# The attention of batches 2 and 3 is put ahead of the gathers of batches 0 and 1

## The chip, the cores and the metric

One core of one Trainium2 chip runs the whole program in one launch. The metric is device time in microseconds (us) from the first to the last instruction. Five engines work side by side, each through its own list of instructions in order: PE (matmuls and transposes; PEld is its weight load), DVE (VectorE), ACT (ScalarE), POOL (GpSimd) and SP, which here only starts transfers. They wait for one another by semaphores. An engine that waits holds up everything that stands behind the waiting instruction on that engine, and nothing else.

## What is computed

Two layers over x of shape (4 batches, 512 positions, 128 features). Each layer adds a gated cross attention and a gated feed-forward part:

```python
x = x + tanh(g_xattn[0]) * L0_xattn(layernorm(x), ctx)   # 16 heads of 8, 154 keys
x = x + tanh(g_ffn[0])   * L0_ffn(layernorm(x))          # router, top 2 of 8 experts, and a shared one
x = x + tanh(g_xattn[1]) * L1_xattn(ctx, ctx, layernorm(x))
x = x + tanh(g_ffn[1])   * L1_ffn(layernorm(x))          # one matrix, picked by argmax

# L1_xattn: each query and head reads 5 positions that it works out itself
loc_x = mod(ref + off + loc, lens); ix = ((loc_x/(S2-1)*2) * S2 - 1) / 2
sk = 0.5 * ((1-dx) * K[floor(ix)] + dx * K[floor(ix)+1]);  sv = the same of V
out = softmax(q . sk / sqrt(8)) @ sv
```

The layer norm is over the 128 features, so batches do not depend on each other.

## The kernel before, in words

Each batch goes through the same stages, and a stage is cut into pieces. A piece is a name such as `A3.2.1.4`: kind, batch, and up to two further numbers. `ORDER` (L57) is one long list of pieces, `order()` (L1497) reads it, and **each of the five engines walks that list from front to end** and issues its share of every piece. So the list sets the order on all engines at once; there is no other scheduler.

- `K`, `V`, `P`, `T`, `S`, `W`: once at the start. Keys (`K.0` those of batch 0, `K.1` of the others), values, biases, the tables from which layer 1 gathers (`T.b`), the split of the first expert weights (`S`), gate and selection (`W`).
- `A0a`, `A0b`: layer norm of X[b] (`norm`, L1011: statistics on DVE, a power on POOL, `xn` on DVE), transposes, query projection. `A0b` also turns the masks to numbers, splits the queries in three bf16 parts, sends them to DRAM and has SP load them and the keys back into `QAs[b]`, `KAs[b]`. Batches 0, 2 and 3 share one such buffer, batch 1 has its own, inside the memory that the gathers use later (`OHA`). For batches 2 and 3 POOL first clears rows of the shared buffer (L550).
- `A1` (four parts): all scores once, DVE takes the greatest of each row from PSUM. `A2`: these go to DRAM and back as three more rows of `QAs`. `A3` (20 units): scores again, ACT takes exp; every five units `pv` on PE sums. `A4a`, `A4b`: divide. `A5a`, `A5b`: output projection and X update.
- `F0a` to `F0h`: layer norm, router, top 2. `F1.b.e.c`, 40 pieces: PE does `up` of expert e, ACT takes Silu, PE does `down` of expert e-1; DVE weighs and adds it in (`weigh`, L1058). `F2`: X update.
- `G0a` to `G0e`: layer norm, query, positions (`G0c`: 18 instructions on DVE, L1334 to L1362), transposed in `G0d`, to DRAM and back. `G1.b.u`, 20 units: a one-hot on DVE from 512 KB of positions that SP loads, matmuls with the tables, ACT and DVE copy and multiply. `G2a`, `G2b`, `G2c`: softmax over the 5 positions and the weighted sum, nearly all on DVE. `G3a` to `G3d`: output projection, layer norm, last matrix, store.
- `Z`: the end of batch 3, in two halves.

All small results of PE go through one PSUM bank (`MISC`), taken in the order of the list; `A1`, `A3` and `G1` share the two banks of `RING`; `down` has two banks (`DOWN`).

In the list before, batch 0 runs alone up to `F0.0`. Then the feed-forward stage of a batch is the frame into which other work is set: `F1.0` holds the attention of batch 1; `F1.1` holds `G0.0`, the gathers `G1.0`, then the attention of batch 2 with `G2.0`; `F1.2` holds `G0.1`, `G1.1`, then the attention of batch 3 with `G2.1`; `F1.3` holds `G1.2`; `G1.3` is left alone.

A norm ends with four instructions on DVE, and PE waits for them:

```python
elif kind == "F0a":
    pe.wait_ge(xn_ready, norm_at["F0a", b] + 1)
    transposes(m, xn)
```

Of the kernel before, what the change touches and what calls it, by code (L numbers as in the profile page):

```python
# [12 lines left out]
B, S, D = 4, 512, 128  # L13
# [45 lines left out]
    A3.0.0.0-4 A3.0.1.0-1 A4a.0.0 T.2.0 A3.0.1.2-3 A4b.0.0 A3.0.1.4 W.0 A3.0.2.0-1 A4a.0.1 A3.0.2.2-3 A4b.0.1
    A3.0.2.4 A3.0.3.0-1 A4a.0.2 A3.0.3.2-3 A4b.0.2 A3.0.3.4 A4a.0.3 A4b.0.3 A5a.0 A5b.0 F0a.0 F0b.0 F0c.0  # L60
    F0g.0 F0h.0 F1.0.0.0-1 F0d.0 F1.0.0.2-3 F1.0.1.0 A0a.1 F1.0.1.1-2 A0b.1 T.2.1 F1.0.1.3 F1.0.2.0-3 F0e.0
    F1.0.3.0-2 A1.1.0-3 A2.1 F1.0.3.3 F1.0.4.0-3 F1.0.5.0 A3.1.0.0-4 A3.1.1.0-1 A4a.1.0 A3.1.1.2-3 A4b.1.0
    A3.1.1.4 A3.1.2.0-1 A4a.1.1 A3.1.2.2-3 A4b.1.1 A3.1.2.4 A3.1.3.0-1 A4a.1.2 A3.1.3.2-3 A4b.1.2 A3.1.3.4
    A4a.1.3 F1.0.5.1 A4b.1.3 F1.0.5.2 A5a.1 F1.0.5.3 F1.0.6.0-3 F1.0.7.0 A5b.1 F1.0.7.1-3 F0a.1 F1.0.8.0-1
    F0b.1 F0c.1 F1.0.8.2-3 F1.0.9.0-2 F0g.1 F1.0.9.3 F2.0 F1.1.0.0-3 F1.1.1.0-1 G0a.0 F1.1.1.2-3 F0h.1 F0d.1
    A0a.2 A0b.2 F1.1.2.0 G0b.0 G0c.0 F1.1.2.1-3 G0d.0 F0e.1 F1.1.3.0-3 F1.1.4.0-3 F1.1.5.0-2 G0e.0 G1.0.0-3
    F1.1.5.3 G1.0.4 F1.1.6.0-1 G1.0.5 F1.1.6.2 G1.0.6 F1.1.6.3 G1.0.7-8 F1.1.7.0-2 G1.0.9-19 A1.2.0-3 A2.2
    G2a.0.0 F1.1.7.3 F1.1.8.0-1 G2b.0.0 G2c.0.0-2 A3.2.0.0 G2c.0.3 A3.2.0.1-4 A3.2.1.0-1 A4a.2.0 A3.2.1.2-3
    A4b.2.0 A3.2.1.4 A3.2.2.0-1 A4a.2.1 A3.2.2.2-3 A4b.2.1 A3.2.2.4 A3.2.3.0 G3a.0 A3.2.3.1 A4a.2.2
    A3.2.3.2-3 G3b.0 A4b.2.2 A3.2.3.4 A4a.2.3 G3c.0 G3d.0 A4b.2.3 A5a.2 A5b.2 F1.1.8.2-3 F0a.2 F1.1.9.0-1  # L70
    F0b.2 F0c.2 F0g.2 F1.1.9.2-3 F2.1 F1.2.0.0-3 F1.2.1.0-1 G0a.1 F1.2.1.2-3 F0h.2 F0d.2 A0a.3 A0b.3 F1.2.2.0
    G0b.1 G0c.1 G0d.1 F1.2.2.1-3 F0e.2 F1.2.3.0-3 F1.2.4.0 G0e.1 F1.2.4.1 G1.1.0-1 F1.2.4.2-3 F1.2.5.0
# [1487 lines left out]
```

## Time and profile before

| | us |
|---|---|
| runs | 820.88, 822.5, 830.18 (median 822.5) |
| profiled execution, span | 827.5 |
| PE busy | 594.3 (72%) |
| DVE busy | 488.1 (59%) |
| ACT busy | 244.6 (30%) |
| POOL busy | 42.7 (5%) |
| DMA, bytes moved | 70.71 MB, mean 85 GB/s |

The profiled execution lies among the three runs. A share over the whole span says little here, since the stages have different limits: the reader should look at PE's idle time stage by stage, at what ended it, and at the granted clock of TensorE, which is 0.86 of full speed over the span.

### The profile page before, as it was taken

Reading aid. Unit: us, or ns where it says so; the run is one execution under the profiler, and the core shown is the slowest. Engines: PE = TensorE matmul, PEld = TensorE weight load, DVE = VectorE, ACT = ScalarE, POOL = GpSimd, SP = SyncE. Lnnn points to the kernel's source line nnn. Section 1 sums busy time; section 2 is a strip of 40 time slices with the busy share of each in tenths; the row PEclk is TensorE's granted clock in tenths of the full one; section 3 lists DMA queues with packets and bytes.
Section 4 is the critical chain, followed back from the end, with each engine's and each line's share of the span. In section 5 each row is a group of like instructions: output and inputs, shape, how many; then the busy total and the mean of one; then the engine's idle time right before and its main releaser. Section 6 shows DMA issues by size and latency. Waiting matters only on the chain.

```text
span 827.5 us, 14660 instructions
## 1 busy us (share of the span) xinstructions
PE 594.3 (72%) x6038; PEld 419.1 (51%) x6038; DVE 488.1 (59%) x1173; ACT 244.6 (30%) x421; POOL 42.7 (5%) x52
## 2 busy tenths in 40 slices
...
GB/s 92 131 248 31 20 2 0 69 1 13 1 1 1 73 190 243 211 1 6 15 7 3 136 208 263 108 6 1 13 0 94 193 248 115 1 159 251 114 135 13
DMA packets 40233, 70.71 MB, mean 85 GB/s; under 512 B 9739, under 2 KB 26492, under 8 KB 39964
## 3 DMA queue, kind: packets, MB, share of 16 engines
...
## 4 chain that ended last, share of the span: by engine, by line
PE 49%; DVE 27%; DMA 9%; issue 6%; ACT 5%; SPq 2%; POOL 1%; POOLq 0%; DVEq 0%; ACTq 0%
PE DOWN L751 12%; PE UP L914 9%; PE RING L950 5%; PE RING L955 3%; DMA OHA<-scratch_positions 3%; DVE nmax L1241 3%; PE MISC L716 2%; PE MISC L725 2%; DVE xn L1026 2%; PE RING L822 2%; DVE OHA L1055 2%; DVE dots L1380 1%; DVE GV L1442 1%; DMA OHA<-scratch_q_parts 1%; PE SUM L738 1%
## 5 line engine op out<-in xcount | busy, mean ns | idle before, releaser
L751 PEld LDWEIGHTS DOWN<-W,hT 128*128 128x128 f32 x1152 | 153.7, 196 | 22.0 <-issue 2.9
L751 PE MATMUL DOWN<-W,hT 128*128 128x128 f32 x1152 | 154.3, 279 | 0.2 <-ACT hT L662 0.2
L662 ACT ACTIVATE hT<-UP,b 128x512 f32<-128x512 f32 x144 | 98.5, 688 | 157.0 <-PE UP L914 156.5
L914 PE MATMUL UP<-xnTf,W 128*128 128x512 f16 x432 | 124.7, 404 | 5.0 <-ACT hT L662 4.6
L950 PE MATMUL RING<-TAB,OHA 128*128 128x32 f16 x2560 | 78.5, 180 | 55.7 <-DVE OHA L1055 34.6
L950 PEld LDWEIGHTS RING<-TAB,OHA 128*128 128x128 f16 x2560 | 74.3, 98 | 63.3 <-DVE OHA L1055 40.8
L689 ACT ACTIVATE GV<-RING 128x256 f32<-128x256 f32 x80 | 30.9, 386 | 150.5 <-PE RING L955 150.5
L1071 DVE SCALAR_TENSOR_TENSOR acc<-DOWN,W,acc 128x128 f32<-128x128 f32 x128 | 36.0, 344 | 59.9 <-PE DOWN L751 53.2
L1055 DVE TENSOR_SCALAR OHA<-OHA,cst 128x2048 f16<-128x2048 bf16 x80 | 59.5, 748 | 13.3 <-DMA OHA<-scratch_positions 12.7
L1241 DVE TENSOR_REDUCE nmax<-RING 128x3 f32<-128x462 f32 (+1 forms) x96 | 53.8, 585 | 15.2 <-PE RING L825 11.2
L914 PEld LDWEIGHTS UP<-xnTf,W 128*128 128x128 f16 x432 | 42.5, 103 | 37.1 <-issue 9.8
L955 PE MATMUL RING<-TAB,OHA 128*128 128x128 f16 x640 | 57.8, 244 | 0.0
L1375 DVE TENSOR_TENSOR prod<-RING,Qx 128x256 f32<-128x256 f32 x60 | 25.4, 423 | 54.0 <-ACT GV L689 53.7
L516 POOL TENSOR_TENSOR rstd<-ve,mhalf 128x4 f32<-128x4 f32 x15 | 15.1, 1009 | 714.3 <-DVE ve L1023 714.3
L955 PEld LDWEIGHTS RING<-TAB,OHA 128*128 128x128 f16 x640 | 43.6, 109 | 0.0
L627 ACT ACTIVATE PT<-RING 128x512 f32<-128x512 f32 x54 | 30.9, 601 | 32.4 <-PE SUM L738 15.6
L716 PE MATMUL MISC<-cst,xn 128*128 128x128 f32 x60 | 12.7, 350 | 36.5 <-DVE xn L1026 36.5
L822 PE MATMUL RING<-mb,identb 128*128 128x462 bf16 (+1 forms) x72 | 27.2, 377 | 14.6 <-DVE nmax L1241 12.2
L1026 DVE TENSOR_SCALAR xn<-X,mv,rstd 128x128 f32<-128x128 f32 x60 | 23.0, 559 | 17.0 <-POOL rstd L516 17.0
L847 PE MATMUL RING<-mbM,identb 128*128 128x512 bf16 x48 | 19.9, 415 | 13.8 <-DMA QAf<-scratch_max_parts 7.9
L716 PEld LDWEIGHTS MISC<-cst,xn 128*128 128x128 f32 x60 | 8.7, 176 | 40.4 <-DVE xn L1026 28.0
L1269 DVE RECIPROCAL rden<-MISC 128x16 f32<-128x16 f32 x16 | 4.1, 258 | 40.9 <-PE MISC L864 40.9
...
## 6 DMA issues: line engine op xcount, KB each, us to landing
...
```

The costliest lines, as they stand in the source:

```text
L627: act.activation(PTs[i % PS], RING[:, i % 2, :], ACT.Exp).then_inc(p_ready, 1)
L662: act.activation(hT[:, i % HS, :], UP[:, i % 2, :], ACT.Silu, bias=b1[:, e, c:c + 1], scale=1.0 / W1SCALE).then_inc(h_ready, 1)
L716: last = pe.transpose(MISC[0:width, t * 128:(t + 1) * 128], src[:, t, :], ident)
L751: last = pe.matmul(DOWN[:, n % 2, t * 128:(t + 1) * 128], hT[:, (k + c) % HS, t * 128:(t + 1) * 128], W2[:, e, c, :], start=(c == 0), stop ...
L822: pe.matmul(o, identb[:], mb[:, t, :].unsqueeze(1).broadcast_to((128, n, S2)), start=True, stop=False)
L914: last = pe.matmul(UP[:, i % 2, :], W1[:, pw, e, c * 128:(c + 1) * 128], xnTf[:, b % 2, px], start=(n == 0), stop=(n == 2))
L950: pe.matmul(o[:, t, j, :], OHM[:, i % RINGS, j, t * 128:(t + 1) * 128], TAB[:, b, 0, part, quad * NQ + j, :], start=((j, t, part) == (0, 0 ...
L955: last = pe.matmul(o[:, t], OHR[:, (b * NQ + quad) % 2, n, t * 128:(t + 1) * 128], TAB[:, b, 1, part, quad * NQ:(quad + 1) * NQ, :], start ...
L1026: last = dve.tensor_scalar(xn[:, t, :], X[:, b, t, :], mv[:, t, 0:1], rstd[:, t:t + 1], ALU.subtract, ALU.mult)
L1055: dve.tensor_scalar(OHM[:, i % RINGS], JBM[:, i % RINGS], cst[:, C_K0:C_K0 + 1], None, ALU.is_equal).then_inc(oh_ready, 1)
L1071: last = dve.scalar_tensor_tensor(out=acc[:, t, :], in0=o, scalar=W9[:, b % 2, t, e:e + 1], in1=acc[:, t, :], op0=ALU.mult, op1=ALU.add)
L1241: dve.tensor_reduce(nmax[:, h:h + n, t], RING[:, i % 2, 0:n * S2].rearrange("p (h k) -> p h k", h=n), AX.X, ALU.max, negate=True).then_inc ...
```

## The change

The computation and the number of matmuls, reductions and transfers stay the same. The list is new, and semaphores that counted loads over all batches are split by batch, so that loads of batch 2 can be issued before batch 1 has used its own:

```diff
-    K.0 A0a.0 A0b.0 P.0 K.1 V.0 A1.0.0-1 T.0.0 T.3.0 A1.0.2 T.1.0 T.0.1 A1.0.3 T.3.1 S.0 A2.0 T.1.1 S.1-2
+    K.0 A0a.0 A0b.0 V.0 A1.0.0-2 P.0 K.1 A1.0.3 S.0 T.0.0 T.3.0 T.1.0 T.0.1 S.1 T.3.1 A2.0 T.1.1 T.2.0 S.2 A3.0.0.0-4
...
+        k0_out = sem("k0_out")
-        kparts_in = sem("kparts_in")
+        kparts_in = [sem(f"kparts_in_{b}") for b in range(B)]
-        qa_in = sem("qa_in")
+        qa_in = [sem(f"qa_in_{b}") for b in range(B)]
...
-                        pe.wait_ge(qa_in, 16 * len(RUNS) * (b + 1))
+                        pe.wait_ge(qa_in[b], 16 * len(RUNS))
-                        pe.wait_ge(kparts_in, 16 * len(SLOT_K) * (b + 1))
+                        pe.wait_ge(kparts_in[b], 16 * len(SLOT_K))
...
-                        act.wait_ge(kparts_out, 64)
+                        act.wait_ge(k0_out, 16)
+                        act.wait_ge(kparts_out, 48)
```

In the new list `A0a.2`, `A0b.2` stand in `F1.0`; `A1.2` to `A5.2` stand in the end of `F1.0` and in `F1.1`, ahead of `G1.0`; `A0a.3`, `A0b.3` stand in `F1.1`; `A1.3` to `A5.3` stand in the first half of `F1.2`, ahead of `G1.1`. `G2.0` and `G2.1`, which lay beside the attention of batches 2 and 3, now close `F1.1` and `F1.2`. `G3.1` goes from `F1.2` to `F1.3`. At the end, `G3c.2` and `G3d.2` stand behind the last `G2c.3`. Line numbers after the list are one higher in the changed kernel.

**First place: PE at the end of the attention of batch 1.** Before, `A5b.1` (pick, then Wo) and the transposes of `F0a.1` (xn):

```order
L722 MATMUL MISC<-bparts,pick 128x512
L725 MATMUL MISC<-Wo,xnT 128x128 x4
L914 MATMUL UP<-xnTf,W 128x512 x3
L751 MATMUL DOWN<-W,hT 128x128 x4
L914 MATMUL UP<-xnTf,W 128x512 x3
L751 MATMUL DOWN<-W,hT 128x128 x4
L914 MATMUL UP<-xnTf,W 128x512 x3
L751 MATMUL DOWN<-W,hT 128x128 x4
L716 MATMUL MISC<-cst,xn 128x128 x4
```

With the change, the same two pieces on PE, from the last transposes of `A4b.1` on:

```order
L865 MATMUL MISC<-cst,OT 128x128 x4
L752 MATMUL DOWN<-W,hT 128x128 x4
L717 MATMUL MISC<-cst,cx 128x128 x4
L723 MATMUL MISC<-bparts,pick 128x512
L726 MATMUL MISC<-Wo,xnT 128x128 x4
L717 MATMUL MISC<-cst,xn 128x128 x4
L752 MATMUL DOWN<-W,hT 128x128 x4
L882 MATMUL MISC<-xnT,Wr 32x512
```

The three feed-forward pieces that stood between the two are gone from there.

**Second place: DVE at the end of `F1.2`.** Before, the sum `G2c.1` (GV) had the divisions of `A4b.3` (rden, cx) beside it, and the norm of the last matrix of batch 1 (BN_STATS) behind it:

```order
L1442 TENSOR_TENSOR GV<-GV,pos 128x2048 x2
L1447 TENSOR_TENSOR GV<-GV 128x2048
L1442 TENSOR_TENSOR GV<-GV,pos 128x1024
L1269 RECIPROCAL rden<-MISC 128x16
L1270 TENSOR_TENSOR cx<-MISC,rden 128x4x32
L1447 TENSOR_TENSOR GV<-GV 128x1024 x2
L1461 TENSOR_TENSOR Qx<-GV 128x512
L1071 SCALAR_TENSOR_TENSOR acc<-DOWN,W,acc 128x128 x4
L1035 SCALAR_TENSOR_TENSOR X<-MISC,tg,X 128x512
```

With the change, the same sum on DVE, and behind it the norm of `F0a.3`:

```order
L1443 TENSOR_TENSOR GV<-GV,pos 128x2048 x2
L1072 SCALAR_TENSOR_TENSOR acc<-DOWN,W,acc 128x128 x4
L1448 TENSOR_TENSOR GV<-GV 128x2048
L1443 TENSOR_TENSOR GV<-GV,pos 128x1024
L1448 TENSOR_TENSOR GV<-GV 128x1024 x2
L1462 TENSOR_TENSOR Qx<-GV 128x512
L1019 BN_STATS st<-X 128x6 x4
L1022 BN_AGGR mv<-st 128x2 x4
L1024 TENSOR_SCALAR ve<-mv 128x4
L1027 TENSOR_SCALAR xn<-X,mv,rstd 128x128 x4
```

The attention of batch 3 no longer lies beside the sum, and the norm that opens the feed-forward stage of batch 3 now stands right behind it.

**Third place: PE between the positions of batch 1 and their transposes (`G0c.1`, `G0d.1`).** Before:

```order
L722 MATMUL MISC<-bparts,pick 128x512
L725 MATMUL MISC<-WqT,QpT 128x128 x4
L927 MATMUL MISC<-QpT,WqT 128x512
L722 MATMUL MISC<-bparts,pick 128x320
L725 MATMUL MISC<-WoffT,QpT 128x80 x4
L716 MATMUL MISC<-cst,pos 80x128 x4
L914 MATMUL UP<-xnTf,W 128x512 x3
```

With the change, PE just ahead of the same transposes (pos); mbM and KA are the first two units of `A3.3`:

```order
L915 MATMUL UP<-xnTf,W 128x512 x3
L752 MATMUL DOWN<-W,hT 128x128 x4
L848 MATMUL RING<-mbM,identb 128x512
L849 MATMUL RING<-QAf,KA 128x512
L717 MATMUL MISC<-cst,pos 80x128 x4
L848 MATMUL RING<-mbM,identb 128x512
L849 MATMUL RING<-QAf,KA 128x512
```

Where the transposes followed the matmuls of `G0c.1` (WoffT) at once, the transposes of `A2.3`, ten feed-forward pieces and one unit of `A3.3` now lie between.

## Rows read from the trace of the kernel before

**Rows 1.** Windows by stage: stretch, width, busy of PE, PEld, DVE, ACT, POOL; PEclk, DMA, GB/s.

```profile
0.00:140.00 140.00, 70.20 (x300) 33.33 (x301) 83.93 (x227) 26.80 (x44) 21.19 (x35) 0.80 0.30 77
140.00:252.00 112.00, 101.77 (x644) 65.17 (x642) 45.43 (x142) 47.67 (x73) 2.02 (x2) 0.96 0.09 16
252.00:433.00 181.00, 144.06 (x1493) 102.47 (x1492) 109.35 (x253) 58.95 (x102) 7.53 (x5) 0.90 0.30 85
433.00:605.00 172.00, 134.73 (x1476) 96.74 (x1476) 104.94 (x233) 54.01 (x96) 7.54 (x5) 0.92 0.31 89
...
697.00:743.00 46.00, 11.95 (x197) 10.06 (x195) 35.21 (x62) 6.66 (x14) 1.01 (x1) 0.66 0.27 76
743.00:827.50 84.50, 44.42 (x854) 39.56 (x854) 59.45 (x131) 11.53 (x30) 2.43 (x3) 0.62 0.44 130
```

**Rows 2.** Windows: sum over seven stretches between 252 and 605 us at half clock.

```profile
sum 51.30, PE 37.34 PEld 28.22 DVE 28.24 ACT 8.79 POOL 0.15; mean PE 5.33 PEld 4.03 DVE 4.03 ACT 1.25 POOL 0.02
```

**Rows 3.** Waits: who waited for whom: us in total, times, longest.

```profile
PE MISC L716 <- DVE pos L1357: 8.9, 2, 6.8
...
PE RING L847 <- DMA QAf<-scratch_max_parts: 7.9, 2, 5.1
```

**Rows 4.** Lines by form, PE: busy, mean ns, then idle before and its releasers.

```profile
L822 PE MATMUL RING<-OHA,identb 128*128 128x462 bf16 x16 | 6.3, 394 | 3.5 <-DMA OHA<-scratch_q_parts 2.7 <-DVE nmax L1241 0.2
...
L716 PE MATMUL MISC<-cst,W 128*9 128x128 f32 x16 | 2.8, 307 | 2.8 <-DVE W L1319 2.8
```

**Rows 5.** Timeline from 590 to 606 us: start, us, engine, line [idle before].

```profile
597.67 1.06 PE L725 MATMUL MISC<-Wo,xnT 128*128 128x128 f32 x8
...
599.55 0.87 DVE L1018 BATCH_NORM_STATS2 st<-X 128x6 f32<-128x128 f32 x4
...
602.17 1.11 DVE L1026 TENSOR_SCALAR xn<-X,mv,rstd 128x128 f32<-128x128 f32 x4 [1.12 <-POOL rstd L516]
603.20 1.12 DVE L1071 SCALAR_TENSOR_TENSOR acc<-DOWN,W,acc 128x128 f32<-128x128 f32 x4
...
603.34 1.12 PE L716 MATMUL MISC<-cst,xn 128*128 128x128 f32 x4 [4.61 <-DVE xn L1026]
```

**Rows 6.** Timeline of DVE from 438 to 450 us: the norm of `A0a.3`.

```profile
442.15 4.24 DVE L1026 TENSOR_SCALAR xn<-X,mv,rstd 128x128 f32<-128x128 f32 x4 [1.12 <-POOL rstd L516]
```

**Rows 7.** Timeline of PE from 426 to 436 us: the first pieces of `F1.2`.

```profile
434.05 2.21 PE L914 MATMUL UP<-xnTf,W 128*128 128x512 f16 x8 [3.06 <-ACT hT L662]
```

**Rows 8.** Windows: `A3.0`, `A3.1`, the gathers `G1.0` and their neighbours.

```profile
88.20:114.80 26.60, 22.25 (x100) 6.56 (x100) 14.06 (x50) 15.60 (x29) 0.00 (x0) 0.89 0.00 1
195.00:215.50 20.50, 17.77 (x90) 5.24 (x90) 1.65 (x6) 12.08 (x24) 0.00 (x0) 1.00 0.00 0
307.00:355.00 48.00, 40.78 (x875) 36.88 (x871) 29.30 (x52) 13.23 (x28) 0.00 (x0) 0.86 0.65 204
```

**Rows 9.** Timeline of DVE, 690 to 750 us: last reduction of `G1.2` to end of `G2c.2`.

```profile
722.28 1.49 DVE L1380 TENSOR_REDUCE dots<-prod 128x160 f32<-128x1280 f32 x1
...
740.72 0.69 DVE L1461 TENSOR_TENSOR Qx<-GV 128x512 f32<-128x512 f32 x1
```

**Rows 10.** Timeline of ACT, 690 to 750 us: Silu of two successive pieces of `F1.3`.

```profile
690.08 0.69 ACT L662 ACTIVATE hT<-UP,b 128x512 f32<-128x512 f32 x1 [0.85 <-PE UP L914]
691.61 0.69 ACT L662 ACTIVATE hT<-UP,b 128x512 f32<-128x512 f32 x1 [0.85 <-PE UP L914]
```

**Rows 11.** Timeline of ACT, 399 to 436 us: a table load and the Silu behind it.

```profile
432.01 1.28 ACT L662 ACT_TABLE_LOAD   x1
433.30 1.27 ACT L662 ACTIVATE hT<-UP,b 128x512 f32<-128x512 f32 x2
```

**Rows 12.** Timeline of DVE, 750 to 828 us: `G1.3` behind the norm of `G3c.2`; `G2c.3.2`.

```profile
771.35 0.42 DVE L1375 TENSOR_TENSOR prod<-RING,QAf 128x256 f32<-128x256 f32 x1 [2.67 <-ACT GV L689]
...
798.07 1.48 DVE L1412 TENSOR_TENSOR GV<-GV,QAf 128x1280 f32<-128x1280 f32 x1
...
801.23 0.29 DVE L1417 TENSOR_TENSOR QAf<-GV 128x128 f32<-128x128 f32 x1
```

65 lines of the change are left out of this document (32 added, 33 removed).

## The prediction

> **What bounds the kernel now.** Five engines wait for one another, so the first view is the table of windows by stage, and in it what is left of each stretch when PE is not busy [rows 1]. Over the first 140 us, in which batch 0 runs alone, PE idles 69.8; from 140 to 252 (`F1.0` with the attention of batch 1) 10.2; from 252 to 433 (`F1.1`) 36.9; from 433 to 605 (`F1.2`) 37.3; from 697 to 743, between the end of `F1.3` and the first gather of batch 3, 34.1; behind that 40.1. DVE is busy for 0.60 of the two middle stages, ACT for 0.32: neither bounds them. So the middle stages are bound by PE's own work plus waits in its list, and these 74 us are what a new list can reach there. The granted clock goes with them: it is 0.96 from 140 to 252 and 0.90 and 0.92 in the two stages with the waits. Between 252 and 605 there are seven stretches at 0.50, the lower level of 1.2 GHz, that follow such waits; they last 51.3 us, and PE is busy for 37.3 of it, so that about half, 18.7, is lost [rows 2].
>
> **Waits that the new list removes.** The list of waits and the lines by form name what ended PE's idle time.
> - The transposes of the positions (`G0d.0`, `G0d.1`) waited 8.9 for DVE's position work [rows 3]. With the change several units of `A3` and, for batch 1, ten feed-forward pieces lie between: -8.9.
> - PE waited twice, 7.9 in all, for the maxima to come back from DRAM [rows 3]; 5.1 of it belongs to batch 0 and stays. Of batch 2, 2.8 goes, since six pieces of `F1.1` stand behind `A2.2`: -2.8.
> - `A1.1.0` waited 2.7 for its queries [rows 4]; it now stands 16 pieces behind their load instead of 8: -2.7.
> - PE waited 4.61 between `A5b.3` and `F0a.3` [rows 5]; `A5b.3` is now far ahead: -4.6.
> - The norms of `A0a.2` and `A0a.3` stood bare before PE. Their last four instructions take 4.24 in all [rows 6] against 1.11 elsewhere [rows 5], about 3 more each. Feed-forward pieces now lie in front; I take half of both as gone: -3.
> - `F1.2` began with 3.06 of waiting for a Silu [rows 7]; parts of `A1.3` now stand there: -3.1.
> - Through `G1.0`, PE idles 7.2 of 48.0 [rows 8]; I take the like for `G1.1`. Both get feed-forward pieces between the units; half of the 14.4: -7 (bounds 0 and 14).
>
> Together -32.
>
> **Waits that it adds.** The end of `F1.1` and of `F1.2` is the place to look. `G2` is nearly all DVE: from the last reduction of dots (722.28) to the end of the sum (741.41) 16 instructions, that reduction among them, take 19.1 [rows 9]. Before, `A3` lay beside it and kept PE at work. Now only feed-forward pieces do, at 1.53 us a piece (the distance of two Silu) [rows 10]. At the end of `F1.1`, 15 pieces follow the last gather: 23.0 us of PE. DVE needs 19.1, three `weigh` of 1.12 [rows 5], and some 3 for the exponential, which stands behind five pieces' Silu on ACT: 25.5. PE then waits 2.5 at `G3a.0`, and the norm of `F0a.2`, queued on DVE behind the sum, is 3.7 long (599.55 to 603.28) [rows 5], of which the transposes of `G3a.0`, as long as those of `F0a.3` (1.12), cover 1.1: 5.1. At the end of `F1.2`, 10 pieces and `A5b.3` (1.06) [rows 5] make 16.4 against 19.1 and two `weigh`, 21.3: 4.9, and 2.6 for the norm, 7.5. Together +13. Each bound: the bare 2.6 of the norm, and, were nothing to cover DVE, 26 an end.
>
> `A5b.1` and `F0a.1` are neighbours now, as `A5b.3` and `F0a.3` were: +4.6 [rows 5]. `G3c.0` and `G3c.1` put a norm of 3.7 behind the router's DVE work with about one piece of cover: +5. Together +23. The waits alone give 23 - 32 = -9.
>
> **The clock.** If the waits at the positions and the batch norms go, so do the half-clock stretches behind them. The ends of both stages keep theirs, and the new bare norm of `F0a.1` makes one. I take a third of 18.7: -6 (bounds 0 and 18.7).
>
> **The beginning.** `F1.0.0.2` no longer stands behind the transposes of the gates, for which PE waited 2.8 [rows 4]: -2.8. `A3.0` took 26.6 with `T.2.0` and `W.0` inside, `A3.1` 20.5 without [rows 8]; `T.2.0` moves into the wait for the maxima, `W.0` stays: half of 6.1, -3. Against it, `P.0` and `K.1` run behind `A1.0.2`, so the weights that `T.0.0` needs are asked for later; no row shows that order, and I take +2. Together -4; the bounds are -9, if `W.0` hides too, and +6, the same 6.1 the other way.
>
> **ACT's tables.** The built list holds 29 table loads instead of 19, since Silu and exponentials alternate more. One takes 1.28, and the Silu behind it starts 0.01 later [rows 11]. Ten are 12.8. A load needs no operand, so it starts as soon as ACT is free, and ACT is free two thirds of the time: +4 (bounds 0 and 12.8). The Trainium skill, "ScalarE: Activation LUTs", section "What ACT_TABLE_LOAD costs", speaks against the change: a switch costs the load and a drain, 2.66 us, and its rules for kernel authors ask to finish one set before the next. By that the ten would be 26.6, as an estimate; the trace agrees on the load and shows no drain behind it.
>
> **The end.** In `G1.3` the norm of `G3c.2` made DVE wait 2.67 for the gather behind it [rows 12]; it leaves, and so does `G2c.3.2`, 3.4 (798.07 to 801.52) [rows 12]. Both now stand behind the last gather, where nothing hides them: 3.4, the norm's 3.7 and some 3 for transposes, copy and matmuls of `G3d.2`, ahead of `Z0` on PE: +10. The gathers get the same 10 back if DVE sets their pace; the positions that SP loads may take part of it: +2 (bounds 0 and +10).
>
> **The sum:** -9 - 6 - 4 + 4 + 2 = -13. The profiled span of 827.5 becomes 814.5. The span is 5.0 above the median of 822.5, within the runs shown; taken from the median, 809.5, so **809**.
>
> **Rivals.**
> - *The end keeps its price.* The gathers of `G1.3` are paced by loads, and the 10 stays whole. For it: the core's DMA share is 0.44 behind 743 [rows 1]. Against: it was 0.65 through `G1.0`, whose units came faster [rows 8]. 8 more, 817: no change that can be told. Smaller misses of the other terms by up to 13 end here too.
> - *DVE becomes the bound at the ends of both stages*, the slower one. Place: `G3a.0`, `G3a.1` and the norms behind them. Priced bare, two times 26 instead of 13: +39, 848. It decides from where the two ends cost 35 together, 831. For it: nothing else on PE is left in the stage. Against: 25 pieces are issued ahead of them, and none needs `G2`.
> - *The switches cost what is printed*, the slower one in small: every one of the ten loads stands before PE's next need, with as much again behind it. From rows, 2.56 each (twice 1.28), 25.6 instead of 4: 831. Against: rows 11. It is the rule of the Trainium skill's page above.
> - That the change doesn't do what it says is out: the built lists differ as shown.
>
> **How the numbers follow.** A measurement of this kernel can tell about 1% from no change. The forecast, 0.51, is faster by more; its own range is 795 to 814. The first rival and what lies about it, 0.28, is within 1%. DVE at the ends has 0.15 and the switches 0.06, both slower: 0.21. The range: 809 less 18 for the favourable bounds of gathers, clock and beginning by about half each gives 791; above, it takes in the switches and the point where DVE decides, 834.
>
> **What would show it.** In the changed trace: no wait of PE for positions in batches 0 and 1; 3 and 5 us of PE's wait at `G3a.0` and `G3a.1`, each followed by 2 to 3 at the next norm; 4 to 5 between `A5b.1` and `F0a.1`; table loads in ACT's idle time; the granted clock from `F1.1` to `F1.2` above 0.92; and a way from the last gather's reduction to the end that is about 10 longer. It would be wrong if either end of stage idles PE for over 15, or if the weights of `T.0.0` come so late that `A3.0` begins well behind 88.2 [rows 8].

## The result and the profile after

The changed kernel takes 784.3 us (median of 4 runs, 781.8 to 787.1); the kernel before took 825.2 beside it. The ratio is 0.949, 95% interval 0.944 to 0.955: 41 us faster, three times the 13 that were forecast, and below the range. A second set of runs (789.3 against 829.0) gave 0.952 (0.947 to 0.958). Below, "against the changed kernel" means against the mean of both, 0.951; a single ratio is known to about 0.005, some 4 us, so two runs have to lie some 5 us apart to be told from each other.

| | before | after |
|---|---|---|
| profiled span, us | 827.5 | 785.3 |
| PE busy | 594.3 | 587.0 |
| DVE busy | 488.1 | 485.2 |
| ACT busy | 244.6 | 256.6 |

The work is the same, so PE's idle time and its clock are what changed. The stages of after follow, in windows from the first Silu of `F1.0` (139.7) to each `F2` and to the first gather of batch 3 (703), to be held against [rows 1]. Columns as there.

```profile
0.00:139.70 139.70, 75.48 (x296) 34.58 (x298) 79.92 (x214) 26.72 (x43) 19.98 (x35) 0.73 0.31 78
139.70:277.60 137.90, 118.24 (x756) 76.40 (x760) 70.44 (x201) 53.49 (x80) 6.52 (x4) 0.96 0.14 23
277.60:426.10 148.50, 127.25 (x1453) 92.90 (x1455) 101.20 (x231) 62.88 (x106) 6.52 (x4) 0.97 0.37 102
426.10:563.60 137.50, 114.64 (x1377) 85.95 (x1377) 84.35 (x192) 54.45 (x93) 3.02 (x3) 0.95 0.34 101
563.60:660.80 97.20, 94.01 (x1149) 77.23 (x1148) 56.48 (x149) 41.56 (x69) 2.01 (x2) 0.93 0.46 139
```

The first 140 us are as long as before: the first Silu came at 139.9 then. They are not the same, though: PE is idle for 64.2 instead of 69.8, and busy for 75.5 instead of 70.1, at a granted clock of 0.73 instead of 0.80. The clock of the two middle stages rose to 0.97 and 0.95, from 0.90 and 0.92 [rows 1]. To compare whole stretches, since pieces moved across the stage borders, the windows from that Silu to the end of `F1.3` and then through the end: the way to the first gather, the gathers `G1.3`, and the rest from the last reduction on. Before:

```profile
139.90:697.40 557.50, 468.27 (x4698) 336.47 (x4696) 309.96 (x759) 199.74 (x334) 18.09 (x13) 0.93 0.29 81
697.40:743.80 46.40, 12.35 (x220) 10.59 (x220) 35.38 (x60) 6.66 (x14) 1.01 (x1) 0.66 0.28 77
743.80:806.80 63.00, 37.06 (x802) 33.48 (x797) 47.11 (x99) 9.72 (x25) 1.01 (x1) 0.64 0.56 168
806.80:827.50 20.70, 6.55 (x28) 5.28 (x28) 11.80 (x32) 1.81 (x5) 1.42 (x2) 0.58 0.05 13
```

After:

```profile
139.70:660.80 521.10, 454.14 (x4730) 332.48 (x4738) 312.47 (x772) 212.39 (x346) 18.08 (x13) 0.95 0.32 88
660.80:703.00 42.20, 11.92 (x151) 9.52 (x150) 30.69 (x55) 6.37 (x13) 1.01 (x1) 0.64 0.31 88
703.00:753.70 50.70, 35.88 (x813) 32.07 (x813) 43.91 (x84) 8.74 (x24) 0.00 (x0) 0.73 0.63 196
753.70:785.30 31.60, 9.58 (x41) 7.65 (x41) 18.26 (x51) 2.40 (x6) 2.42 (x3) 0.56 0.06 17
```

In the first rows PE is idle for 557.5 - 468.3 = 89.2 before and 67.0 after, and busy for 14.1 less with the same matmuls: 36.4 us, of which 22.3 are waits and 14.1 are put down to the clock (e5_warm below measures what the clock is worth). The end gives the other 5.6: 4.2 ahead of the gathers, 12.3 in them, and 10.9 back behind them.

PE's waits of after, by whom it waited for, with total, times and longest:

```profile
PE MISC L717 <- DVE xn L1027: 49.7, 10, 15.9
...
PE MISC L717 <- DVE Qx L1462: 12.5, 2, 8.3
...
PE MISC L717 <- DVE QAf L1358: 5.5, 1, 5.5
...
PE DOWN L752 <- DVE acc L1072: 2.2, 1, 2.2
...
PE UP L915 <- ACT hT L663: 1.7, 3, 0.9
...
PE MISC L723 <- ACT QpT L585: 0.9, 2, 0.7
...
PE RING L849 <- DMA QAf<-scratch_max_parts: 0.7, 1, 0.7
...
PE MISC L717 <- DVE pos L1358: 0.6, 1, 0.6
```

Two rows of short waits of the same list before, which the prediction did not count; the first is the `QpT` row of above, and the second has no row after:

```profile
PE MISC L722 <- ACT QpT L585: 4.7, 6, 0.9
...
PE MISC L864 <- DVE X L1035: 3.3, 4, 0.9
```

Positions: 8.9 before [rows 3], 0.6 now (batch 3's 5.5 is its own line, `QAf`, in both). Maxima: 7.9 [rows 3], 0.7 now. The new waits are those for `Qx`, the end of `G2`, 12.5. They stand at the ends of `F1.1` and `F1.2` (PE rows of the timeline from 396 to 407 us, and from 549 to 563.5; idle before in brackets). The first row, from the timeline from 251 to 257 us, is the norm of `F0a.1` behind `A5b.1`:

```profile
256.54 0.69 PE L717 MATMUL MISC<-cst,xn 128*128 128x128 f32 x2 [4.67 <-DVE xn L1027]
...
402.13 0.66 PE L717 MATMUL MISC<-cst,Qx 128*128 128x128 f32 x4 [4.25 <-DVE Qx L1462]
...
405.83 1.11 PE L717 MATMUL MISC<-cst,xn 128*128 128x128 f32 x4 [3.04 <-DVE xn L1027]
...
558.97 1.12 PE L717 MATMUL MISC<-cst,Qx 128*128 128x128 f32 x4 [8.29 <-DVE Qx L1462]
...
562.60 1.11 PE L717 MATMUL MISC<-cst,xn 128*128 128x128 f32 x4 [2.51 <-DVE xn L1027]
```

### The profile page after: what moved, and what is told of

Its sections match the earlier page's. It is cut to its first block, busy times and chain, and to the rows that moved or that the text cites. A ratio compares the mean times of both kernels' runs of the same rounds, so it can differ in the third digit from the quotient of the medians.

```text
span 785.3 us, 14664 instructions
## 1 busy us (share of the span) xinstructions
PE 587.0 (75%) x6028; PEld 416.3 (53%) x6038; DVE 485.2 (62%) x1173; ACT 256.6 (33%) x431; POOL 41.5 (5%) x52
## 4 chain that ended last, share of the span: by engine, by line
PE 49%; DVE 29%; DMA 8%; ACT 7%; issue 4%; POOL 2%; SPq 1%; POOLq 0%; ACTq 0%; DVEq 0%
PE DOWN L752 11%; PE UP L915 9%; PE RING L951 5%; DMA OHA<-scratch_positions 4%; DVE nmax L1242 3%; PE RING L956 3%; DVE xn L1027 2%; DVE OHA L1056 2%; PE RING L823 2%; PE MISC L717 2%; PE MISC L726 2%; PE SUM L738 2%; PE SUM L739 2%; DVE GV L1448 2%; DVE dots L1381 2%
## 5 line engine op out<-in xcount | busy, mean ns | idle before, releaser
L752 PEld LDWEIGHTS DOWN<-W,hT 128*128 128x128 f32 x1152 | 151.5, 194 | 24.1 <-ACT hT L663 3.4
L915 PE MATMUL UP<-xnTf,W 128*128 128x512 f16 x432 | 121.6, 395 | 2.3 <-ACT hT L663 1.7
L951 PEld LDWEIGHTS RING<-TAB,OHA 128*128 128x128 f16 x2560 | 74.0, 98 | 48.8 <-DVE OHA L1056 27.7
L690 ACT ACTIVATE GV<-RING 128x256 f32<-128x256 f32 x80 | 30.7, 384 | 135.6 <-PE RING L956 120.0
L956 PE MATMUL RING<-TAB,OHA 128*128 128x128 f16 x640 | 54.6, 235 | 0.0
L823 PE MATMUL RING<-mb,identb 128*128 128x462 bf16 (+1 forms) x72 | 27.7, 384 | 20.2 <-DVE nmax L1242 11.0
L956 PEld LDWEIGHTS RING<-TAB,OHA 128*128 128x128 f16 x640 | 41.4, 105 | 0.0
L826 PE MATMUL RING<-KA,QAf 128*128 128x154 bf16 x192 | 27.5, 250 | 0.0
```

What stands on the lines that cost most here:

```text
L752: last = pe.matmul(DOWN[:, n % 2, t * 128:(t + 1) * 128], hT[:, (k + c) % HS, t * 128:(t + 1) * 128], W2[:, e, c, :], start=(c == 0), stop ...
L823: pe.matmul(o, identb[:], mb[:, t, :].unsqueeze(1).broadcast_to((128, n, S2)), start=True, stop=False)
L915: last = pe.matmul(UP[:, i % 2, :], W1[:, pw, e, c * 128:(c + 1) * 128], xnTf[:, b % 2, px], start=(n == 0), stop=(n == 2))
L951: pe.matmul(o[:, t, j, :], OHM[:, i % RINGS, j, t * 128:(t + 1) * 128], TAB[:, b, 0, part, quad * NQ + j, :], start=((j, t, part) == (0, 0 ...
L956: last = pe.matmul(o[:, t], OHR[:, (b * NQ + quad) % 2, n, t * 128:(t + 1) * 128], TAB[:, b, 1, part, quad * NQ:(quad + 1) * NQ, :], start ...
```

## The experiments

e5_warm and e12_posalone have the code of before, e6_tables and e11_best add lines to that of the changed kernel; in the others it is the changed kernel's, and only the list differs.

### What the parts bring: four spliced lists

**e1_sems**: the list of before, with the new semaphores.

```diff
# the code of the changed kernel, and in it
-ORDER (changed)
+ORDER (before)
```

> The order of before with the semaphores of the change, so the order's share is taken out. Theory M (the whole 41 us come from the order): 825, within 1% of before, and PE's gap at A1.1.0 for its queries stays about 2.7. Rival R1 (the per-batch semaphores let A1, A3 or the first F1 piece start sooner by themselves): 815 or less, and the waits at A1.1.0 or at the first Silu are gone.

Measured: 0.9986 of before (0.996 to 1.001), and PE still waits 2.1 at `A1.1.0`. The semaphores do nothing by themselves.

**e2_start**: the new list up to `F0d.0`, then the rest of the old one.

```diff
-... F1.0.0.2-3 F0d.0 F1.0.1.0-1 A0a.1 F1.0.1.2 A0b.1 (changed to the end)
+... F1.0.0.2-3 F0d.0 F1.0.1.0 A0a.1 F1.0.1.1-2 A0b.1 (before, to the end)
```

> The changed order up to F0d.0, the order of before from there on. The prediction on record gives the beginning -4: 821. Theory M (the first Silu of F1.0 came at 139.9 before and at 139.7 after, so the beginning gave nothing): 825, with the first Silu of F1.0 at 139.7 and everything behind it as in before. Rival R2 (the two orders of the beginning differ in what they leave behind, say the loads): over 830.

Measured: 0.9999 (0.997 to 1.003). The new beginning is worth nothing that can be told. Over all the traces here the first Silu of `F1.0` comes at 137.9 to 140.9 with it, and at 139.1 to 140.6 with the old one.

**e4_b2**: the new list up to `G0b.1` without `A1.3`, then the rest of the old one.

```diff
-... F0a.2 A1.3.0 F0b.2 ... G0a.1 F0e.2 G0b.1 F1.2.3.0 G0c.1 A2.3 F1.2.3.1-3 (changed to the end)
+... F0a.2 F0b.2 ... G0a.1 F0e.2 G0b.1 G0c.1 G0d.1 F1.2.3.0-3 (before, to the end)
```

> Batch 2 alone is moved by a stage: the changed order up to G0b.1 without the units of A1.3, then the order of before. Theory M (each batch moved brings about half of the 36 us between 140 and F2.3, waits and clock together): F2.1 at 426 to 430, the stage F1.2 as long as before (172), in all 815 to 820, 5 to 10 below before, and the rest (30) belongs to the second half, the move of batch 3. Rival R4 (the two stages share the gain evenly): 805. Rival R5 (both moves are needed, since the first only shifts waits to the seam): 825 or more.

Measured: 0.972 (0.967 to 0.976), 23 below before. `F2.1` comes at 413 us against 433, and the stage behind it is about as long as before (167 against 172). The 815 to 820 of theory M was wrong: I had read batch 2's share from the changed kernel's `F2.1` at 426 and overlooked that it has much of `A1.3` ahead of it. The 805 of rival R4 came out, but not its reason, an even share of the two stages, as the next run shows.

**e3_end**: the new list up to `F2.3`, then the rest of the old one.

```diff
-... G1.3.0-5 G2a.3.0 ... G1.3.8-10 G2a.3.1 G3a.2 ... G2c.3.3 G3c.2 G3d.2 Z0.0-1
+... G1.3.0-3 G3a.2 G1.3.4 G2a.3.0 G3b.2 ... G1.3.7 G3c.2 G1.3.8-9 G2a.3.1 G3d.2 ... G2c.3.3 Z0.0-1
```

> The changed order up to F2.3, the order of before from there on. From F2.3 to the end before took 130.1 and after 124.5. Theory M (the end gives what the two traces show): 784 + 5.6 = 790, with the gathers of batch 3 at 62 again instead of 50 and 22 from the last gather's reduction to the end instead of 33. The prediction on record gives the end +2, so by it this run is 782. Rival R3 (the gathers were slow before only because the stages ahead of them ran late or left loads in the queue): they take 50 with the old order too, the end takes 22, and the run is near 774.

Measured: 0.959 (0.954 to 0.963), 34 below before and 6 above the changed kernel. So batch 2 brings 23, batch 3 another 11, the end 6 (5.6 in the windows above). The gathers of batch 3 took 63 again, so R3 falls.

### The clock

**e5_warm**: the old list and the old code, with dummy matmuls ahead of eight waits.

```diff
+    WARM = {("A1",1,0): 8, ("A0a",2): 11, ("G0d",0): 7, ("A3",2,0,0): 9,
+            ("A0a",3): 11, ("G0d",1): 24, ("F0a",3): 16}
...
+    if n := WARM.get(piece, 0):
+        pe.wait_ge(ot_ready, before(piece, "A4a"))
+        for _ in range(n):
+            pe.matmul(SUM, identb, identb x4, start=True, stop=True)
```

(The places are seven; the text below says eight.)

> The order of before, with dummy matmuls (128x512, into the bank SUM while nothing uses it) on PE ahead of eight of its waits: 7 to 24 of them, sized to end before the wait does; the waits themselves stay as long. It asks what the clock alone is worth, without the waits. Theory C (the prediction's way to price it: half of PE's busy time at half clock, 18.7 between 252 and 605): 10 to 19 below before, 806 to 816 against 825, and F2.2 that much earlier than 604.4. Rival C0 (PE at half clock only uses up slack that DVE or ACT gives back): within 4 of before. If C holds, the waits' own time is 36 less this much of the gain in the middle.

Measured: 0.985 (0.981 to 0.990), 12 below before (8 to 16), with the waits as long as they were, the dummies inside them. The middle stages, from the first Silu to the end of `F1.2`, before and with the dummies:

```profile
139.90:604.40 464.50, 380.61 (x3612) 264.44 (x3610) 259.23 (x627) 160.22 (x268) 17.08 (x12) 0.92 0.26 70
...
139.10:592.20 453.10, 387.86 (x3698) 265.56 (x3696) 258.65 (x627) 160.21 (x269) 17.08 (x12) 0.96 0.26 72
```

The sums over all stretches at half clock between 140 us and `F2.2` show what changed. Before:

```profile
sum 72.00, PE 54.47 PEld 38.83 DVE 37.76 ACT 14.46 POOL 1.16; mean PE 4.95 PEld 3.53 DVE 3.43 ACT 1.31 POOL 0.11
```

With the dummies:

```profile
sum 37.60, PE 30.70 PEld 23.36 DVE 18.92 ACT 7.78 POOL 1.01; mean PE 4.39 PEld 3.34 DVE 2.70 ACT 1.11 POOL 0.14
```

In the changed kernel:

```profile
sum 34.70, PE 21.69 PEld 17.83 DVE 18.67 ACT 6.92 POOL 2.06; mean PE 3.62 PEld 2.97 DVE 3.11 ACT 1.15 POOL 0.34
```

Half of PE's busy time that left the half clock, (54.5 - 30.7)/2 = 11.9, is what the run gained. The Trainium skill, "TensorE: Matmul & The Clock Gate", section "Terms", gives the penalty as the throttled time times (1 - K/N), where K of N clock pulses are let through; here it is half of 34.4, or 17 as an estimate. The measurement decides for the smaller number, since PE was idle for part of those stretches. For the changed kernel the rule by busy time gives (54.5 - 21.7)/2 = 16, near the 14 of the windows.

### ACT's tables

**e6_tables**: 18 exponentials between the Silus of `F1.1` and `F1.2`.

```diff
                     act.activation(hT[...], UP[...], ACT.Silu, ...).then_inc(h_ready, 1)
+                    if b in (1, 2) and c == 1:
+                        act.activation(spare[:], b1[:, e, :], ACT.Exp)
```

> The changed kernel with 18 more exponentials of 128x4 on ACT, one behind a Silu of each of the 18 layers of F1.1 and F1.2, so that ACT must switch its table up to 36 times more in these two stages. Theory M (a load stands in ACT's idle time, as the ten that the change added did): at most +5 on the changed kernel, 784 to 790. Rival by rows (each load of 1.28 stands before PE's next need): +46, 830. Rival of the Trainium skill's page, 2.66 each: +96, 880. The prediction's third, 0.4 each: +14, 798.

Measured: 0.965 (0.960 to 0.970), 12 above the changed kernel. The trace has 63 table loads against 29. Two of its groups by line (busy, mean ns, idle before), the Silu's and the added exponential's:

```profile
L664 ACT ACT_TABLE_LOAD x30 | 38.5, 1283 | 1.1 <-PE UP L918 0.8
L667 ACT ACT_TABLE_LOAD x18 | 23.1, 1283 | 0.3
```

34 loads and 18 small exponentials cost 12 together, about 0.35 a load (0.2 to 0.5 by the intervals) if the exponentials cost nothing. The prediction's third of 1.28 holds; theory M's "at most +5" does not, nor do the +46 and the +96 of the two rivals.

### Positions, gathers and DVE's queue

**e9_pos**: in the changed list, the positions' transposes directly behind `G0c` again.

```diff
-    G0c.0 A3.2.0.3-4 A3.2.1.0 F0d.1 A3.2.1.1-4 A3.2.2.0 A4a.2.0 G0d.0
+    G0c.0 G0d.0 A3.2.0.3-4 A3.2.1.0 F0d.1 A3.2.1.1-4 A3.2.2.0 A4a.2.0
-    G0c.1 A2.3 F1.2.3.1-3 F1.2.4.0-3 F1.2.5.0-2 A3.3.0.0 G0d.1
+    G0c.1 G0d.1 A2.3 F1.2.3.1-3 F1.2.4.0-3 F1.2.5.0-2 A3.3.0.0
```

> The changed kernel with the transposes of the positions (G0d.0, G0d.1) directly behind G0c.0 and G0c.1 again, so that PE waits for DVE's fifteen position instructions with nothing between. It puts one of the removed waits back alone. By the prediction's term: +8.9 and the half clock behind it, some +3, so 796 to 800. Rival D (in these stretches PE is ahead of DVE or of the loads anyway and makes the wait up later; the positions also reach DRAM sooner): within 4 of the changed kernel, with the two waits back in the list of PE's waits.

Measured: 0.973 (0.969 to 0.976), 18 above the changed kernel. Its list of waits:

```profile
PE MISC L718 <- DVE pos L1359: 14.1, 3, 6.8
```

```profile
sum 58.30, PE 34.34 PEld 23.47 DVE 34.98 ACT 10.47 POOL 3.01; mean PE 3.82 PEld 2.61 DVE 3.89 ACT 1.16 POOL 0.33
```

The second row is the sum over the stretches at half clock from 140 us to `F2.2`. Two waits of 6.8 are back, and the half clock of the middle grows from 35 us (PE busy for 22) to 58 (34). 13.5 of waits and (34 - 22)/2 = 6 of clock make 20, near the 18 measured. Nothing makes them up later.

**e12_posalone**: in the old list, those transposes alone behind five feed-forward pieces.

```diff
-    G0c.0 F1.1.2.1-3 G0d.0 F0e.1 F1.1.3.0-3
+    G0c.0 F1.1.2.1-3 F0e.1 F1.1.3.0-1 G0d.0 F1.1.3.2-3
-    G0c.1 G0d.1 F1.2.2.1-3 F0e.2 F1.2.3.0-3
+    G0c.1 F1.2.2.1-3 F0e.2 F1.2.3.0-1 G0d.1 F1.2.3.2-3
```

> The order of before with the transposes of the positions alone moved: G0d.0 behind F1.1.3.1 and G0d.1 behind F1.2.3.1, five feed-forward pieces (7.7) behind DVE's position work instead of none or three. No batch moves by a stage. Theory M (a wait of PE is worth itself and a third of the half clock behind it): the two waits, 2.2 and 6.8, go, with 17 of half clock: -9 -5, so 13 to 15 below before, 814 to 816. Rival D (the gathers' loads start later by as much and the stage ends no sooner): within 4 of before.

Measured: 1.005 (1.002 to 1.009): 4 slower, and the rival is right. PE no longer waits for positions, but for what is late next. Its waits (list), then two rows of its timeline, PE, 464 to 486 us:

```profile
PE RING L949 <- issue: 25.9, 2, 21.1
...
PE DOWN L750 <- DVE acc L1070: 5.1, 2, 2.6
```

```profile
467.57 2.05 PE L750 MATMUL DOWN<-W,hT 128*128 128x128 f32 x8 [2.56 <-DVE acc L1070]
...
484.16 1.02 PE L949 MATMUL RING<-TAB,OHA 128*128 128x32 f16 x32 [4.86 <-issue]
```

The pieces now in front run into a `weigh` that stands behind the eighteen position instructions in DVE's list, and the first gather comes no sooner (484.2; 482.9 before). From the first position instruction to the first gather it is one chain, over DVE, PE, ACT, DRAM and SP, of 24.3 us for batch 1 before and 25.6 in this run, and the old list has too little beside it: about 7 us stay idle, wherever the transposes stand. In the changed list the chain of batch 1 is 40.4 long with 3.7 idle, with `A3.3` in it.

**e14_adjacent**, and its two parts **e16_seven** and **e17_one**: pieces at `MISC` put directly behind the piece ahead of them, as before.

```diff
# e16_seven; e14_adjacent has the last line too, e17_one has it alone
+    F0b.1 F0c.1 / G0b.0 G0c.0 / G3c.0 G3d.0 / F0b.2 F0c.2 / G3c.1 G3d.1 / F0b.3 F0c.3 / G0a.2 G0b.2
+    G0b.1 G0c.1        (was: G0b.1 F1.2.3.0 G0c.1)
```

> The changed kernel with eight pieces that share the bank MISC put directly behind the one before them, as they stood in before: F0c.1, G0c.0, G3d.0, F0c.2, G0c.1, G3d.1, F0c.3 and G0b.2. Theory H (the short waits of PE at MISC, under 1.5 us each, which the prediction didn't count, are worth what the list of waits shows, 0.6 to 1.2 each): 5 to 9 more than the changed kernel. Rival (waits so short are made up behind): within 2.

> Seven of the eight pieces put adjacent at MISC: F0c.1, G0c.0, G3d.0, F0c.2, G3d.1, F0c.3 and G0b.2; G0c.1 stays where the change has it. In the run with eight, the two traces lie 9.5 further apart behind G0c.1 than ahead of it (PE waits 8.4 at DOWN for a weigh that stands behind the eighteen position instructions on DVE) and the rest is spread. Theory Q (the queue behind G0c.1 is about half of the 20): 8 to 13 more than the changed kernel. Rival H (short waits are all of it, G0c.1 only one of eight): 17 more.

> G0c.1 alone put directly behind G0b.1, so that DVE's position work of batch 1 stands ahead of the weigh for which F1.2.3.0 and its follower wait. Theory Q: 8 to 11 more than the changed kernel. Rival H: 1 to 3 more. The two runs should add up to the 20 of the run with eight if nothing overlaps.

Measured against the changed kernel: eight +22 (0.978, 0.972 to 0.984), seven +6 (0.958, 0.954 to 0.962), `G0c.1` alone +11 (0.964, 0.958 to 0.970). The eight cost more than twice the 5 to 9 expected, and the seven less than the 8 to 13. So the seven short waits are worth under 1 us each, as the list of waits says, and one place is worth more than the seven together. The two parts add up to 17, not 22; the difference is no more than the three intervals allow. e17_one, timeline of PE, 445 to 470 us, the single row for which PE waited long:

```profile
458.16 2.05 PE L753 MATMUL DOWN<-W,hT 128*128 128x128 f32 x8 [7.73 <-DVE acc L1073]
```

DVE from 446 to 461 us says why: the `weigh` for which that bank waits begins when the position work, which now came first, is done.

```profile
449.19 0.49 DVE L1336 TENSOR_TENSOR pos<-MISC,cst 128x320 f32<-128x320 f32 x1 [8.39 <-PE MISC L727]
...
456.54 0.32 DVE L1364 TENSOR_SCALAR wts<-pos 128x320 f32<-128x320 f32 x1
456.89 1.12 DVE L1073 SCALAR_TENSOR_TENSOR acc<-DOWN,W,acc 128x128 f32<-128x128 f32 x4
```

One feed-forward piece between `G0b.1` and `G0c.1` puts the `weigh` ahead of the block and saves 11 us.

### The ends of the two stages

**e7_norms**: `F0a` to `F0g` of batches 2 and 3 among the gathers, `F2` and four pieces ahead of `G3a`.

```diff
+    ... F1.1.4.3 F0a.2 G1.0.14-15 F1.1.5.0 F0b.2 ... F0c.2 ... F0g.2 ... G2c.0.3 F1.1.9.3 F2.1 F1.2.0.0-3 G3a.0
+    ... G1.1.11 A5b.3 F1.2.7.0 G1.1.12-13 F0a.3 G1.1.14-15 F0b.3 ... F1.2.9.3 F2.2 F1.3.0.0-3 G3a.1
```

> The changed kernel with the norms and the router of batches 2 and 3 (F0a, F0b, F0c, F0g) put in between the gathers, ahead of G2, A5b.3 with them, and with F2 and the first four pieces of the next F1 ahead of G3a.0 and G3a.1. It takes away what the two ends of stage wait for. Theory M (the ends cost what the gaps show, 7.3 and 10.8, and the half clock behind the second): 18 to 24 less than the changed kernel, 760 to 766. Rival D (DVE is the bound there; the norm only moves its time into the gathers, which get longer by as much): within 6 of the changed kernel, with the gaps gone at G3a and new ones in G1.0 and G1.1.

Measured: 0.948 (0.943 to 0.953), 3 below the changed kernel, less than can be told. The two waits for `Qx` shrank from 12.5 in all to 5.2, and nothing came of it: PE waited 5.6 and 4.7 for the norms that now stand among the gathers and 4.3 for a Silu instead. DVE is the bound there, read from how busy it is. A window that begins at the last unit of `G1.0`, in the changed kernel to the norm of `F0a.2`, and then in this one to the norm of `G3c.0`, the next on DVE:

```profile
376.50:404.70 28.20, 21.44 (x157) 17.77 (x155) 25.56 (x44) 11.45 (x16) 1.01 (x1) 0.97 0.28 51
```

```profile
385.50:429.70 44.20, 38.11 (x272) 27.52 (x272) 40.60 (x77) 17.42 (x25) 1.01 (x1) 1.00 0.19 33
```

DVE is busy for 25.56 of 28.2 and 40.60 of 44.2, 0.91 and 0.92. The norm and the router that went in among the gathers made `G1.0` end 9 us later (385.5 against 376.5).

**e10_bare**: the feed-forward pieces taken from between the gathers and laid under `G2`.

```diff
-    G1.0.1-4 F1.1.3.1 G1.0.5 F1.1.3.2 G1.0.6-7 ... G1.0.19 F1.1.6.1-3 G2a.0.0 ...
+    G1.0.1-7 A5a.2 G1.0.8-12 A5b.2 ... G1.0.19 G2a.0.0 F1.1.3.1-3 F1.1.4.0 G2b.0.0 F1.1.4.1-3 F1.1.5.0-1 G2c.0.0 ...
```

> The changed kernel with the feed-forward pieces taken out from between the gathers of batches 0 and 1 and laid under G2 instead: the 20 units of G1.0 and of G1.1 run bare, and 27 and 17 pieces instead of 15 and 10 cover DVE's G2. By the prediction's terms: the gathers lose the 7 that the interleaving was given, the two ends of stage gain their 7.3 and 10.8: 4 to 11 less than the changed kernel. Rival D (DVE and PE together bound the whole run from the first gather to the norm, so it does not matter where the pieces stand): within 4. Rival G (bare gathers run at DVE's pace with PE half idle, and more is lost there than the ends give back): 5 to 15 more.

Measured: 0.961 (0.958 to 0.965), 8 above the changed kernel, as rival G had it. Gathers of batch 0 and what follows up to the norm, in the changed kernel (second profile of it, c_after):

```profile
320.40:374.30 53.90, 48.92 (x958) 43.87 (x956) 40.10 (x78) 17.23 (x34) 4.51 (x2) 0.97 0.64 198
374.30:402.50 28.20, 21.54 (x157) 17.78 (x155) 25.58 (x43) 11.47 (x16) 1.01 (x1) 0.96 0.27 51
```

In e10_bare:

```profile
318.40:374.20 55.80, 34.92 (x815) 31.38 (x812) 36.34 (x66) 9.01 (x23) 4.51 (x2) 0.76 0.64 186
374.20:414.90 40.70, 39.27 (x288) 32.86 (x287) 29.06 (x57) 19.07 (x27) 1.01 (x1) 1.00 0.20 36
```

Bare, the twenty units take no less time (55.8 against 53.9, at a clock of 0.76 instead of 0.97) and PE sits idle for 21, so the pieces between them were free; under `G2` they cost 12.5.

### The end, and a faster version

**e8_end**: `Z0.0-1` ahead of `G3c.2`, `G3d.2` behind `Z1.1`.

```diff
-G2c.3.3 G3c.2 G3d.2 Z0.0-1 Z1.0-1
+G2c.3.3 Z0.0-1 G3c.2 Z1.0-1 G3d.2
```

> The changed kernel with Z0 ahead of G3c.2 and G3d.2 behind Z1.1. The last norm of batch 2 (3.7 on DVE) then lies beside the transposes and the copy of Z0 on PE and ACT instead of ahead of them. Theory M (behind the last gather everything is one chain through DVE, of which 3.7 comes off as far as Z0 covers it): 3 to 6 less than the changed kernel, with 27 to 30 from the last gather's reduction to the end instead of 32.6. Rival (DVE's own work is the chain, whatever order PE has): within 1 of the changed kernel.

Measured: 0.945 (0.939 to 0.950), 5 below the changed kernel, hardly more than can be told. The trace has 27.7 from the last reduction to the end instead of 31.6: the one chain through DVE, shortened by what `Z0` covers.

**e13_g3c**: `G3c.2` behind `G1.3.15`, `G3d.2` behind `G1.3.18`.

```diff
-G1.3.13-15 G2a.3.2 G1.3.16-18 G2b.3.2 ... G2c.3.3 G3c.2 G3d.2
+G1.3.13-15 G3c.2 G2a.3.2 G1.3.16-18 G3d.2 G2b.3.2 ... G2c.3.3
```

> The changed kernel with the last norm of batch 2 and what follows it (G3c.2 behind G1.3.15, G3d.2 behind G1.3.18) put back among the gathers of batch 3. By the prediction's +10 at the end and -10 in the gathers, of which the loads would keep 8: the end gets 8 to 10 shorter, the gathers 0 to 3 longer, 5 to 8 less than the changed kernel. Theory M (the gathers of the end are DVE's, 43 of 50 us, so what is put among them lengthens them by itself and by the wait for POOL and PE in it): the gathers 6 to 13 longer, the end 8 to 11 shorter, within 4 of the changed kernel.

Measured: 0.951 (0.947 to 0.955), no change that can be told. In the trace the gathers grow from 50.7 to 54.3, and the rest shrinks from 31.6 to 24.0.

**c_after**: the changed kernel again, with no edit; the second set of runs told above.

> The changed kernel once more, as the measure for the others on the same chip. All theories: 0.949 of before, within half a per cent.

**e11_best** and **e15_nowarm**: `e8_end`'s order and cover ahead of `F0a.1`; e11_best also has dummies ahead of ten waits.

```diff
-    F1.0.9.1 A4a.1.2 ... A4b.1.3 F1.0.9.2 A5a.1 A5b.1 F0a.1 F1.0.9.3
+    A4a.1.2 ... A4b.1.3 F1.0.9.1 A5a.1 A5b.1 F1.0.9.2-3 F0a.1
+    WARM = {G3a.0: 14, F0a.2: 9, G3c.0: 9, G3a.1: 28, F0a.3: 8, G0a.3: 18, G0d.3: 18, G1.3.0: 60, Z0.0: 55, Z2.0: 8}
```

> The changed kernel with the three edits that the runs so far speak for: Z0 ahead of G3c.2; three pieces of F1.0.9 around A5b.1, two of them between it and F0a.1, where PE waits 4.7; and dummy matmuls ahead of ten waits, seven of them in the end, to hold the clock. Theory M: the end's order -3, the cover -4, the clock at a third of a us for each us of half clock that goes, as in the run with dummies in before: of 120 us of half clock behind 140 some 60 go, but two thirds of these lie in the end, where PE is idle more than busy, so -5 to -10; together 772 to 778. Rival D (the end is DVE's and the loads', whatever PE's clock): -4 in all, near 782.

> The last run of the set before without its dummy matmuls: Z0 ahead of G3c.2, and the pieces of F1.0.9 around A5b.1. It tells the dummies' share from that of the order. Theory M: the order -4 to -7 on the changed kernel (782 to 785), the dummies the rest, 6 to 9. Rival (the order did it all): 776.

Measured: 776.2, 0.938 (0.933 to 0.942), 11 below the changed kernel, with the dummies; 0.948 (0.944 to 0.953), 2 below and no change that can be told, without. So e11_best is the fastest version here, and the dummies are worth 9 of its 11. The cover for `F0a.1` cut its wait from 4.7 to 2.9. The windows of e11_best to the ends of `F1.2`, `F1.3` and of the run show clocks of 0.98, 0.98 and 0.81 (PE's busy time includes the dummies):

```profile
139.40:557.00 417.60, 374.08 (x3658) 258.45 (x3658) 256.38 (x624) 170.78 (x278) 16.06 (x11) 0.98 0.29 77
557.00:652.00 95.00, 89.62 (x1150) 76.03 (x1150) 56.61 (x150) 41.51 (x69) 2.01 (x2) 0.98 0.47 142
652.00:771.70 119.70, 88.94 (x1162) 62.68 (x1159) 92.92 (x188) 17.29 (x43) 3.41 (x4) 0.81 0.40 118
```

## Why the prediction was right in its sign and wrong in its size

The mechanism held for the middle stages: PE's waits in the middle stages, and the clock behind them, were what a new list could take away. Three terms of the sum were mis-sized: the waits removed (32 taken, some 48 measured), the clock (6 taken, 14 measured) and the end (2 longer taken, 6 shorter measured).

| step | forecast | measured |
|---|---|---|
| waits removed | -32 | about -48 |
| waits added | +23 | +26 |
| clock | -6 | -14 |
| beginning | -4 | 0 |
| ACT's tables | +4 | within the waits; 10 loads of about 0.35 |
| end | +2 | -6 |
| sum | -13 | -42 (spans) |

**Waits added: right in sum, partly by luck.** At `G3a.0` 4.3 and then 3.0 at the norm (5.1 was forecast for both), at `G3a.1` 8.3 and 2.5 (7.5), between `A5b.1` and `F0a.1` 4.7 (4.6). At `G3c.0` 1.0 and at `G3c.1` none (5 was forecast for both). A `down` waited 2.2 for a `weigh` (at 318.0 us), which was not forecast. Together 26: the two ends cost 5.5 more than forecast, and `G3c` 4 less. That DVE sets the pace there was priced as a rival at 26 an end; e7_norms speaks for it (DVE busy for 0.91 and 0.92), but 7 to 11 is the price.

**Waits removed: the step that failed.** Most of what was listed is gone from the list of waits: positions, maxima, `A1.1`'s queries, `A5b.3`, the Silu at `F1.2` ([rows 3, 4, 5, 7] against 0.6, 0.7, none, none and 0.9 above). Through the gathers PE's waits for the one-hot fell by 7.2 (14.8 to 7.6 in the windows up to the end of `F1.3`), the 7 that was forecast. The norms of `A0a.2` and `A0a.3` are not gone: PE waited 3.5 for each before and waits 3.0 and 3.1 now, so 0.9 of their 3 came. That makes 29 of the 32. The idle time fell by 22.3 with 26 added, so some 48 were removed; this 48 is worked out, not counted. The other 19 are waits that the prediction left out as too short to be looked at one by one: PE at `MISC` for ACT's `QpT` fell from 4.7 to 0.9, for DVE's `X` from 3.3 to none, with its like at a dozen other rows, none of which held PE for more than 1.5 at once. Seven such places, put back in e16_seven, cost 6; the rest is read from the lists alone.

Where the prediction named the right wait it named too simple a reason: pieces ahead of the positions' transposes do not help by themselves (e12_posalone), nor do they help if they make DVE do the position work ahead of a `weigh` (e17_one). In the changed list the attention of batches 2 and 3 lies within the chain from positions to gather, and PE idles 3.7 of the chain of batch 1 instead of 7. That it no longer lies beside `G2`, which keeps DVE busy, may have helped too; no run shows that by itself. Put back bare in the changed list, the two waits are 6.8 each and cost 18; the term had 8.9.

**The clock: the rule right, the size wrong.** Half of PE's busy time at half clock was the price, and e5_warm measures that: 12 gained (8 to 16), 11.9 by the rule. What failed is "a third of 18.7": the base left out the stretches ahead of 252 and at short waits, and most of them went, not a third (busy time at half clock 54.5 to 21.7).

**The beginning: wrong.** e2_start gives 0. The idle time did fall, by 5.6 up to the first Silu (69.8 to 64.2; 65.5 in e2_start), but PE's busy time rose by as much with the same matmuls (70.1 to 75.5; 72.5 in e2_start). For this the sum had no term; that the clock is the whole of it is not shown. The reason against the gain that the prediction gave, a later load of the weights of `T.0.0`, is not what the trace shows: PE waited 3.7 for that load and 3.9 before. The first exponential of `A3.0` did come later, at 93.0 instead of 89.2, which the prediction had named as a sign of being wrong; from 60 to 88 us the granted clock was 0.50, and 0.74 before.

**The tables: right.** e6_tables charges about 0.35 a load, the prediction 0.4. The Trainium skill's figure, "ScalarE: Activation LUTs", section "What ACT_TABLE_LOAD costs", is 2.66 for a switch. The trace agrees on the load (1.28), and shows no drain: the Silu follows 0.01 behind the load [rows 11]. ACT is busy for a third of the time, and the 30 loads at the Silu had 1.1 of idle time ahead of them in all, so they start as soon as ACT is free.

**The end: one half right.** The way behind the last gather grew by 10.9 (+10 forecast). The gathers did not give back the 2 left of it, but 12.3, and the way to them 4.2. The norm of `G3c.2`, by which the prediction explained it, is at most a part: put back among them, though later than it stood before (e13_g3c), it lengthens them by 3.6, about the 3.7 that a norm is long. The old list's gathers took 63 also behind the new middle (e3_end), so the cause lies in the places of `G3a.2`, `G3b.2`, `G3c.2` and `G2a.3` to `G2c.3`. DVE's waits show what went: before, it was idle for 15.9 of the 63.0, of which 4.2 went for the positions that SP loads, 8.9 for ACT's copies (2.7 of these behind the norm) and 1.1 for POOL in the norm; now it idles 6.8 of 50.7 and waits for no load. So the loads did set a part of the pace before, as the first rival had it, and no longer do. Which of the moved pieces did that stays open.
